# Edge stage of a graph network kernel: sums turned, 128 columns per group from its least destination

### Which function is being tuned?

```python
h = jnp.maximum(_layernorm(x), 0.0)
w = jax.nn.silu(edge_attr_64 @ We1 + be1) @ We2 + be2      # per edge
m = w * (h[src] @ Wlin)                                    # message of each edge
agg = jax.ops.segment_sum(m, dst, num_segments=6250)       # sum by destination
out = jax.nn.silu(agg @ Wn1 + bn1) @ Wn2 + bn2             # per node
return x + h + out
```

### What does the change do?

The sums are turned: the messages are loaded as weights and the one-hot matrix is moved, so that a pass gives features by destinations instead of destinations by features. A pass covers 128 columns of the sums that begin at the group's least destination, not at a block's edge; a loop over further windows of 128 stays for groups that span more. The destinations have their group's least one subtracted once, ahead of the stage (a small matmul and one subtraction over all of them). The one-hot matrix has two buffers, and the compare for group g is put ahead of the sums of group g - 1. After each pass VectorE still makes the compare for a next window, used or not. The node stage's first product reads the sums as they are; its transposes and the copies behind them are gone.

```diff
-            def one_hots(g, b):
-                step(dve.tensor_scalar(dl_f[:, :], dst_f[:, bass.ds(g * U, U)], neg_base[:, bass.ds(b, 1)], None, ALU.add))
-                dve.tensor_tensor(hot_f[:, :, :], iota_ps..., bc(dl_f[:, :], P), ALU.is_equal).then_inc(lin.hot, 1)
+            def one_hots(g, s):
+                dve.wait_ge(next_hot, hots)
+                dve.sem_inc(passed, 1)
+                compare(hot_f[s % 2], dst_f[:, bass.ds(g * U, U)]).then_inc(lin.hot, 1)
...
+            def group_sums(g, s):
+                dve.reg_mov(nth, 0)
+                with dve.Fori(dve.snap(span[0], min_val=0, max_val=NB * P - 1),
+                              dve.snap(span[1], min_val=1, max_val=NB * P), P) as d:
...
+                    dve.wait_ge(lin.summed, pairs)
+                    add_sums(d, s).then_inc(lin.added, 1)
+                    step(dve.tensor_scalar(dl_f[:, :], dst_f[:, bass.ds(g * U, U)],
+                                           neg_base[:, bass.ds(dve.snap(nth, min_val=0, max_val=NB), 1)], None, ALU.add))
+                    compare(hot_f[s % 2], dl_f[:, :]).then_inc(next_hot, 1)
...
                     messages(g, it + (s // RING + 1), s % RING)
-                    group_sums(g - 1)
-                    first_hots(g)
+                    one_hots(g, s)
+                    group_sums(g - 1, s - 1)
...
-                with pe.Fori(first, end) as b:
+                pe.wait_ge(lin.hot, g + 1)
+                with pe.Fori(span[0], span[1], P):
                     pe.reg_add(pairs, pairs, 1)
                     pe.wait_ge(lin.added, pairs)
-                    pe.wait_ge(lin.hot, hots)
+                    pe.wait_ge(next_hot, pairs)
                     for h in range(2):
                         for i in range(4):
-                            last = pe.matmul(pc[:, 0:F], hot_f[:, 2 * i + h, :], msgs[s % 2][:, h, i, :],
+                            last = pe.matmul(lin_sums[s % 2], msgs[s % 2][:, h, i, :], hot_f[s % 2][:, 2 * i + h, :],
                                              start=(h == 0 and i == 0), stop=(h == 1 and i == 3))
...
-            def mlp_turn(k, n):
-                if k > 1:
-                    pe.wait_ge(up.ht, k - 1)
-                for j in range(n):
-                    last = pe.transpose(pa[:, k % 2, j * P:(j + 1) * P], agg_lin[:, k * RB + j, :], ident[:, :])
-                last.then_inc(up.turned, 1)
...
             def mlp_up(k, n):
-                pe.wait_ge(up.ht, k + 1)
                 if k > 1:
                     pe.wait_ge(up.out, k - 1)
-                pe.matmul(pb[:, k % 2, 0:n * P], wn1_sb[:, :], bt[k % 2][:, 0:n, :].rearrange("p b q -> p (b q)"),
+                pe.matmul(pb[:, k % 2, 0:n * P], wn1_sb[:, :], agg_t[:, k * RB * P:(k * RB + n) * P],
                           start=True, stop=True).then_inc(up.mm, 1)
```

More of the change, by code:

```diff
@@ L101, in gnn_kernel @@
         agg_gcn = agg[:, :].rearrange("p (b c) -> p b c", b=NB)
-        agg_lin = agg[:, 0:NB * F].rearrange("p (b c) -> p b c", b=NB)
+        ACOLS = NB * P + P
+        agg_t = agg[:, 0:ACOLS]
         tmsg = sb("tmsg", [P, NB, HID], fp32)
@@ L187, in gnn_kernel @@
         dl_f = sb("dl_f", [P, U], fp32)
-        hot_f = part(shared3, 0, U * P).rearrange("p (u d) -> p u d", u=U)
+        hot_f = [part(m, at, U * P).rearrange("p (u d) -> p u d", u=U)
+                 for m, at in ((shared3, 0), (shared1, 8 * F))]
         ea_t = part(shared3, U * P, 4 * P)
@@ L206, in gnn_kernel @@
         loop_lo = [v[:, HC:HC + LO].bitcast(bf16).rearrange("p (d t) -> p d t", t=T) for v in loop_words]
+        base_row = loop_words[0][0:1, 0:HALVES * P]
+        ones_row = loop_words[0][0:1, HALVES * P:HALVES * P + P]
         src_four = part(shared2, 3 * HC + LO, KC * HEAD // 2, bf16).rearrange("p (c t) -> p c t", t=HEAD)
@@ L235, in gnn_kernel @@
         mlp_out = [pc, pd]
+        lin_sums = [pc[:, 0:P], pf[:, 0:P]]
+        base_ps = pf[:, 0:HALVES * P]
         row_ps = pc[0:1, :]
@@ L313, in gnn_kernel @@
         lin = Pass("lin")
+        next_hot = sem("next_hot")
+        base_in = sem("base_in")
+        base_out = sem("base_out")
         ea_loaded = [sem(f"ea_loaded{s}") for s in range(RING)]
@@ L351, in bank_rows, with group_span @@
             return row_banks[n][2 * k + q // 4][0:1, (q % 4) * P:(q % 4) * P + (G1 if k else P)]
+        def group_span(eng, regs, g):
+            eng.load(regs, bounds[0:1, bass.ds(g * 2, 2)])
         def group_blocks(eng, regs, g):
-            eng.load(regs, bounds[0:1, bass.ds(g * 2, 2)])
+            group_span(eng, regs, g)
+            eng.reg_alu(regs[0], regs[0], 7, ALU.arith_shift_right)
+            eng.reg_add(regs[1], regs[1], P - 1)
+            eng.reg_alu(regs[1], regs[1], 7, ALU.arith_shift_right)
             return eng.snap(regs[0], min_val=0, max_val=NB - 1), eng.snap(regs[1], min_val=1, max_val=NB)
@@ L722, in _ @@
                 edge_act((ITERS - 1) * RING + s + 1)
-            def mlp_turned(k, n):
-                act.wait_ge(up.turned, k + 1)
-                if k > 1:
-                    act.wait_ge(up.mm, k - 1)
-                act.activation(bt[k % 2][:, 0:n, :], pa[:, k % 2, 0:n * P].rearrange("p (b q) -> p b q", q=P),
-                               ACT.Copy).then_inc(up.ht, 1)
             def mlp_silu(k, n):
@@ L737, in mlp_silu @@
                                bias=bn1_col[:, :]).then_inc(up.out, 1)
[L739 to L743, removed]
+            for k in range(BATCHES + 1):
+                mlp_silu(k, RB if k < BATCHES else 1)
         @block.vector
@@ L786, in _ @@
             dve.tensor_copy(um_f[:, :, :], um_i[:, :, :]).then_inc(um_ready, 1)
-            step(dve.tensor_scalar(mm_i[:, :], mm_i[:, :], 7, None, ALU.arith_shift_right))
             step(dve.tensor_copy(mm_f[:, :], mm_i[:, :]))
@@ L1082, in batch @@
                 step(dve.tensor_tensor(rows, rows, all_rows(bn2_all[:, :], n), ALU.add))
+            step(dve.memset(ones_row, 1.0))
+            dve.tensor_copy(base_row, bounds[:, :].rearrange("a (g m) -> a m g", m=2)[:, 0, :]).then_inc(base_in, 1)
             with dve.Fori(0, BATCHES) as k:
@@ L1086, in _ @@
             batch(BATCHES, 1)
-            step(dve.memset(agg[:, 0:NB * F], 0.0))
+            step(dve.memset(agg_t, 0.0))
             dve.sem_inc(passed, 1)
             step(dve.tensor_copy(iota_ps, iota_f[:, :]))
+            dve.sem_inc(lin.added, 1)
+            dve.sem_inc(next_hot, 1)
+            of_group = dst_f[:, :].rearrange("p (g u) -> p g u", u=U)
+            dve.wait_ge(base_out, 1)
+            step(dve.tensor_tensor(of_group, of_group, bc(base_ps[:, 0:G], U), ALU.subtract))
             dve.sem_inc(passed, 1)
-            dve.reg_mov(pairs, 0)
-            dve.sem_inc(lin.added, 1)
             def messages(g, turns, s):
@@ L1105, in messages, with compare @@
                                       rows[:, h, :, :], ALU.mult).then_inc(msg_ready, 1)
+            def compare(to, offsets):
+                return dve.tensor_tensor(to[:, :, :], iota_ps.rearrange("p (a d) -> p a d", a=1).to_broadcast([P, U, P]),
+                                         bc(offsets, P), ALU.is_equal)
             hots = dve.alloc_register("hots_dve")
-            dve.reg_mov(hots, 0)
-            def one_hots(g, b):
-                step(dve.tensor_scalar(dl_f[:, :], dst_f[:, bass.ds(g * U, U)], neg_base[:, bass.ds(b, 1)], None, ALU.add))
-                dve.tensor_tensor(hot_f[:, :, :], iota_ps.rearrange("p (a d) -> p a d", a=1).to_broadcast([P, U, P]),
-                                  bc(dl_f[:, :], P), ALU.is_equal).then_inc(lin.hot, 1)
-                dve.reg_add(hots, hots, 1)
@@ L1116, in first_hots @@
[L1116 to L1119, removed]
-                    dve.sem_inc(passed, 1)
[L1121 to L1127, removed]
+            dve.reg_mov(hots, 1)
@@ new lines, in one_hots, with add_sums @@
+            def one_hots(g, s):
+                dve.wait_ge(next_hot, hots)
+                dve.sem_inc(passed, 1)
+                compare(hot_f[s % 2], dst_f[:, bass.ds(g * U, U)]).then_inc(lin.hot, 1)
+            def add_sums(first, s):
+                a = agg_t[:, bass.ds(first, P)]
+                return dve.tensor_tensor(a, a, lin_sums[s % 2], ALU.add)
+            nth = dve.alloc_register("nth_dve")
+            dve.reg_mov(pairs, 0)
+            def group_sums(g, s):
+                dve.reg_mov(nth, 0)
+                with dve.Fori(dve.snap(span[0], min_val=0, max_val=NB * P - 1),
+                              dve.snap(span[1], min_val=1, max_val=NB * P), P) as d:
+                    dve.reg_add(nth, nth, 1)
+                    dve.reg_add(pairs, pairs, 1)
+                    dve.reg_add(hots, hots, 1)
+                    dve.wait_ge(lin.added, pairs)
+                    dve.sem_inc(passed, 1)
@@ L1128, in group_sums @@
                     dve.wait_ge(lin.summed, pairs)
-                    a = agg_lin[:, bass.ds(b, 1), :].rearrange("p a c -> p (a c)")
```

(39 more changed lines are left out.)

### What did one profiled run look like?

The page is one execution under the profiler, slowest core; times in us unless marked ns, Lnnn a source line. Parts: engine busy times, 40 slices in busy tenths (PEclk is TensorE's granted clock), DMA queues, the critical chain, the costliest instruction groups (busy, mean ns, idle before and its releaser), DMA issues.

```text
span 4345.4 us, 72614 instructions
## 1 busy us (share of the span) xinstructions
PE 3154.4 (73%) x20697; PEld 2319.2 (53%) x20698; DVE 2236.3 (51%) x5097; ACT 939.8 (22%) x2068; POOL 1494.1 (34%) x1601
## 2 busy tenths in 40 slices
PE   6979999999969846656656666666665666655567
PEld 5623567777769834444444444444454444444455
DVE  8999999999964423333333333333333333333333
ACT  4111344556521111111111111111111111111112
POOL 0000000000000065555555555555555455444452
PEclk8989999999989967777767777877787767777788
DMA  1000112222259722222222222222222122211221
GB/s 50 0 0 31 60 75 90 105 105 120 105 206 348 258 60 56 63 57 56 59 53 60 59 57 54 59 58 56 54 62 60 46 55 53 51 48 49 50 56 45
DMA packets 278864, 324.83 MB, mean 75 GB/s; under 512 B 231023, under 2 KB 238344, under 8 KB 266142
## 3 DMA queue, kind: packets, MB, share of 16 engines
q1 hardware_dynamic: 227518, 217.13, 15.1%
q0 software_dynamic: 51168, 106.07, 9.3%
HBM read 238.00 MB, written 85.09 MB: 74 GB/s over the span
## 4 chain that ended last, share of the span: by engine, by line
PE 44%; another core or an unknown queue 33%; DVE 12%; issue 7%; DVEq 2%; ACT 1%; DMA 0%; ACTq 0%; SPq 0%; POOL 0%; POOLq 0%
PE pc L1448 9%; PE pb L1271 7%; PE pa L1271 7%; DVE shared L1112 5%; PE pc L1265 5%; PE pd L1265 4%; PE pb L1430 4%; PE pd L1229 2%; DVE shared L1104 2%; DVE dl_f L1111 1%; PE pa L1419 1%; PE pf L1231 1%; PE pb L1426 1%; PE pb L1356 1%
## 5 line engine op out<-in xcount | busy, mean ns | idle before, releaser
L481 POOL DMA_INDIRECT shared<-lin_table,idx x1568 | 1479.2, 943 | 1276.6 <-ACT idx L588 486.0
L1448 PE MATMUL pc<-shared 128*128 128x128 f32 x3904 | 672.7, 340 | 736.2 <-DVE shared L1112 591.9
L1448 PEld LDWEIGHTS pc<-shared 128*128 128x128 f32 x3904 | 624.3, 249 | 783.5 <-DVE shared L1112 633.8
L1130 DVE TENSOR_TENSOR agg<-agg,pc 128x128 f32 x244 | 70.0, 287 | 1558.7 <-remote 1209.0
L713 ACT ACTIVATE shared<-pa,be_col 128x512 f32<-128x512 f32 x392 | 253.6, 684 | 2301.4 <-remote 1327.7
L1430 PE MATMUL pb<-we_sb,shared 128*128 128x128 f32 x3136 | 533.2, 314 | 178.6 <-ACT shared L713 94.2
L1430 PEld LDWEIGHTS pb<-we_sb,shared 128*128 128x128 f32 x3136 | 443.3, 215 | 288.2 <-issue 171.3
L1112 DVE TENSOR_TENSOR shared<-pe_iota,dl_f 128x1024 f32<-128x1024 f32 x440 | 538.6, 1224 | 15.1
L510 POOL DMA_DIRECT2D lin_table<-c x12 | 9.2, 770 | 1498.4 <-issue 1309.9
L947 DVE TENSOR_SCALAR shared<-col_h,shared 128x784 bf16<-128x784 f16 x1092 | 402.6, 416 | 5.0 <-issue 4.5
L1104 DVE TENSOR_TENSOR shared<-pb,shared 128x512 f32<-128x512 f32 x392 | 255.3, 682 | 226.3 <-remote 204.8
(11 more groups left out here) (228 smaller groups left out, 3295.5 us busy)
## 6 DMA issues: line engine op xcount, KB each, us to landing
adjacency<-shared SPq DMA_DIRECT2D x49, 1568.0 KB, 5.6
shared<-adjacency SPq DMA_DIRECT2D x49, 1568.0 KB, 8.8
shared<-in_edge_attr_dram SPq DMA_DIRECT2D x195, 256.0 KB
shared<-lin_table,idx POOLq DMA_INDIRECT x1568
lin_table<-c POOLq DMA_DIRECT2D x12, 256.0 KB, 7.1
out_dram<-xr SPq DMA_DIRECT2D x12, 256.0 KB
shared<-in_dst_dram SPq DMA_DIRECT2D x1, 512.0 KB
shared<-in_src_dram SPq DMA_DIRECT2D x1, 512.0 KB
```

The source lines that it names most:

```text
L481: pool.indirect_dma_start(out=dest(s, j), out_offset=None, in_=table, in_offset=bass.IndirectOffsetOnAxis(ap=idx[:, s, j:j + 1], axis=0)). ...
L1448: last = pe.matmul(pc[:, 0:F], hot_f[:, 2 * i + h, :], msgs[s % 2][:, h, i, :], start=(h == 0 and i == 0), stop=(h == 1 and i == 3))
```

### How long did it take before?

| what | value |
|---|---|
| time of an execution, median of 3 | 3527.79 us |
| span of the profiled execution | 4345.4 us |
| its mean granted TensorE clock | 0.818 of full speed |
| its TensorE busy share | 73% |
| its VectorE, ScalarE, GpSimd busy shares | 51%, 22%, 34% |
| gathers of the edge stage (GpSimd, L481) | 1568, mean 943 ns |
| matmuls of the sums (L1448) | 3904, mean 340 ns |
| one-hot compares (VectorE, L1112) | 440, mean 1224 ns |
| adds of the sums (VectorE, L1130) | 244, mean 287 ns |
| multiply of half a group's messages (VectorE, L1104) | 392, mean 682 ns |

### What happened to the run time?

Run time stayed within half a per cent, down by 0.26%.

| | before | after |
|---|---|---|
| median of 9 runs | 3526.85 us | 3518.60 us |
| lowest, highest | 3526.15, 3529.42 | 3516.32, 3519.37 |
| ratio, 95% interval | | 0.9974 (0.9966 to 0.9983) |
| profiled execution | 4345.4 us | 3517.3 us |
| TensorE, VectorE, GpSimd busy | 73%, 51%, 34% | 84%, 59%, 42% |

The two medians are 8.25 us apart, 0.23%; the ratio on record is 0.9974, 0.26%. The profile of the kernel after is as long as its timed executions (a timed execution is 1.7 us longer than its own span); that of the kernel before was 818 us longer, so their shares cannot be laid side by side.

What follows compares the result with a forecast made beforehand. The prediction took GpSimd's gather issue to bound the edge stage, so only work behind the last gather counted: 5.0 us before the first node product plus 5.3 in the node stage, 10.3 in all, giving 3518 us (3508 to 3526).

Steps and rivals of the forecast that it cites:

- The edge stage is bound by GpSimd's issue of gathers: Edge stage: gather issue, one per 1.251 us, sets the pace of all 1568 gathers, not TensorE or VectorE.
- waits for gathered rows: Edge stage, first profile before the change: the 818 us beyond a timed execution were taken as waits for gathered rows.
- The 48 passes that went bring nothing: Edge stage: the 48 passes removed lie in time TensorE and VectorE have over, so they bring nothing there.
- The forecast's price of a pass: Edge stage: each removed pass was put at 2.46 us of matmul at most, with a 1.22 us compare and an add.
- The sum behind the last gather: Last messages to first node product: 12.0 us becomes about 7.0, 5.0 saved; with the node stage's 5.3, 10.3.
- 12 times 0.44: Node stage, paced by TensorE: transposes take 0.44 us in each of 12 batches, so removing them gives 5.3 us.
- the way to a slower kernel: Node stage: TensorE enters and stays at 1.2 GHz, products grow by some 20 us, 3538; slower by over 0.2% had 0.05.
- The last gather's time: End of edge stage: the last of 1568 gathers starts at 3480.8 us and its messages at 3484.1.
- the check: Whole kernel before: last messages at 3484.1 plus 44.0 us to the span's end gives 3528.1, against 3527.8 measured.

### Why was the prediction right?

The forecast was 3518 us (3508 to 3526), measured are 3518.6; faster by more than 0.2% had 0.74 of the chances, and the medians are 0.23% apart (0.26% by the ratio on record).

**The main cause.** The kernel became 8.25 us faster, and what was gained lies behind the last gather. From the last messages to the end two traces of ordinary length show 45.6 us before and 37.3 after. Of the difference, 1.7 us come from VectorE's order (the last group's compare now fills the 1.06 us in which VectorE waited for the pass before it, and one subtraction is gone), 2.6 from a copy and transposes that no longer precede the first node product, and 3.9 from the node stage without its transposes. Each of these varies with TensorE's clock at the end: a second profile of the kernel after has 34.6 us in place of 37.3, and the first of the kernel before 44.0 in place of 45.6.

**The edge stage is bound by GpSimd's issue of gathers: right, and shown.** The forecast took the pace of the first 40 gathers, 1.251 us each, for all 1568, against a profile in which the stage was 42% longer. With one of eight gathers left out the kernel took 3273.7 us, 244.9 less; 196 times 1.248 is 245. A second profile of the kernel before was 3529.5 us long and had no such waits. The 818 us of the first profile belonged to that one execution. The forecast called them waits for gathered rows, and that was wrong, though nothing in its sum hangs on it: in that trace ScalarE's silu, which needs no gathered row, starts 34.7 us after its product has ended (third group), and the second half of a group's messages 23.9 us after the first. The engines that use the rows came late, and the gathers waited for them; what held them up is not shown.

**The 48 passes that went bring nothing: right, and shown.** With 48 passes put back into other groups the time was 3518.48 us. With a pass more in each of 192 groups it was 3555.4, since a group's chain on TensorE then takes 10.19 us against 9.99 of gathers. With half of the gathers left out in both kernels, TensorE bounds the stage and the same change is worth 235 us, 3016.2 against 2781.2. So the change removes much work, and this kernel has no use for it: within the edge stage the gain went into idle time (VectorE's ahead of the messages grew from 707.9 to 1171.8 us) and into a lower clock. From 1560 to 3470 us TensorE was busy 1510.6 us after the change at a granted clock of 0.82, and 1521.2 us with the 48 passes put back at 0.85. The forecast's price of a pass, 2.46 us of matmul at most, was too low (the same trace has one of 3.46 us, and two passes of one group start 3.84 us apart where TensorE sets the pace), which costs nothing where passes are free.

**The sum behind the last gather: the mechanism right, one size off.** The forecast had 12.0 us becoming 7.0 from the last messages to the first node product; two clean traces have 12.75 becoming 8.42, so 4.3 saved instead of 5.0. In it the last pass was set at 2.2 us and took 3.78 (3.41 in a second profile). For the node stage the forecast had 12 times 0.44, 5.3 us; 3.9 were saved. The batch's pace did fall by 0.44, from 2.19 to 1.75 us. What was missed is the start: the transposes had also been work in which TensorE's clock could come up, and without them the first products may run at 1.2 GHz, 3.75 us for two instead of 1.95. They do not always: in a second profile of the kernel after they took 1.96, and the node stage 26.6 us instead of 28.9. With the transposes put back as mere load only 3.3 us came back and not 7. The forecast named this clock as the way to a slower kernel, with 20 us; it costs 2.3 us, because the clock comes up within the first two batches.

The Trainium skill says in TensorE: Matmul & The Clock Gate, Part 1, that "the default state is throttled, and activity releases the throttle". The traces agree: behind 6.02 us of idle time the pass took 3.78 us, and behind 1.14 us it took 2.02. In between the idle time alone does not decide: behind 3.57 us the pass took 3.78, behind 3.94 us in another kernel 2.84.

**The last gather's time: up to 4 us late, cancelled.** The forecast put the last messages at 3484.1. The profile after has 3480.0, a second one of the same kernel 3482.8. The mean of 1.251 us over the first 40 gathers counts two slow first steps (1.32 and 1.28 us) as if they came back all along; behind them the pace is 1.248, and the last gather started at 3477.4 in the profile after and not at 3480.8; its rows are used 2.6 us after its start and not 3.3. Executions differ besides: a gather takes 944 ns in one and 947 in another, and 1568 of them make 4 us of that. The forecast also laid a span (3528.1) beside a timed median (3527.8), which is 1.7 us longer than a span. That the check came out within 0.3 us is therefore partly luck. The forecast took its 10.3 us from the measured time and not from this sum, so the difference, 10.3 us for 8.25, shows what the reasoning was worth.

**Left on the table.** With the last group's compare and the sums before it made ahead of its messages, and four unused products on TensorE in the last wait, the kernel took 3516.84 us beside 3520.97 of the kernel after on one chip. On another chip the order alone gave 3514.15 us and order and products together 3514.37, so the order is what shows in the times; the products show in traces alone (31.1 us from the last messages to the end instead of 33.9). One of the two compares that stood between the last messages and the last pass, 1.22 us with 0.22 of subtraction, is for a next window that no group here has: there are 196 passes for 196 groups.

### What carries over to other kernels?

Before a stage's work is cut, count what its slowest issuer has to issue: here 1568 gathers at 1.25 us set a stage in which TensorE is busy 79% of the time, and a change that is worth 235 us where half of the gathers are left out was worth 8 us. A long profile should be taken again before its waits are believed; the pace of a stretch in which nothing waits, times the count, gave the start of the last messages to within 4 us (the first steps, which are slower, should be left out of the pace). What follows the last transfer is on the path whole, so order it separately: everything that doesn't need the last rows goes ahead of them. Work for TensorE in the wait kept its clock up in two traces; that it pays beyond the order was not shown in times.

### What did the runs show of the hardware that was not expected?

- A profiled execution can be 818 us (23%) longer than timed ones of the same kernel: 4345.4 us in one profile, 3529.5 in the next, with GpSimd idle 1276.6 and 479.4 us before the gathers, and ScalarE and VectorE held up at places where no gather is waited for.
- Work taken off an engine that waits need not show as idle time. With 8018 matmuls instead of 8797 from 1560 to 3470 us TensorE's granted clock was 0.82 instead of 0.85, and its busy time 1510.6 instead of 1521.2 us: 9% fewer matmuls, 0.7% less busy time.
- Five filler products that ended 3.57 us before the last pass did nothing for it (3.78 us, as without them). With VectorE's order changed, the pass took 2.84 us behind 3.94 us of idle time, and 2.02 us with four filler products that ended 1.14 us before it.
